# Layer norm with a full mean matrix, and separate instruction orders for the first and last pair

**Profiler page.** How to read it: one execution, slowest core, us unless ns; L and a number is a source line. 1 busy time by engine, 2 the same in 40 slices (tenths; PEclk the granted TensorE clock), 3 DMA queues, 4 the chain that set the end, 5 groups by cost and what they waited for, 6 DMA issues and landing times.

```text
span 1034.2 us, 29123 instructions
## 1 busy us (share of the span) xinstructions
PE 964.5 (93%) x10716; PEld 605.8 (59%) x10716; DVE 790.7 (76%) x1328; ACT 793.5 (77%) x2810; POOL 688.5 (67%) x683
## 2 busy tenths in 40 slices
PE   4799999999999999999999999999999999999876
PEld 2465565656656565655757566565665656565463
DVE  4776987778777887769878798778877788785942
ACT  3795878878688786987779786887868878698751
POOL 4845895469854795658946588556984579574650
PEclk9898999999999999999999999999999999999998
DMA  6000000000000000000000000000000000000000
GB/s 198 2 2 1 2 2 2 12 2 2 12 3 12 2 2 12 3 12 2 12 1 3 12 2 12 2 12 1 3 11 3 12 2 2 12 3 2 2 12 11
DMA packets 14935, 10.65 MB, mean 10 GB/s; under 512 B 3491, under 2 KB 14029, under 8 KB 14797
## 3 DMA queue, kind: packets, MB, share of 16 engines
q1 hardware_dynamic: 10572, 6.70, 2.2%
q10 hardware_dynamic: 4224, 2.10, 0.7%
HBM read 6.69 MB, written 2.10 MB: 9 GB/s over the span
## 4 chain that ended last, share of the span: by engine, by line
PE 49%; POOL 24%; ACT 11%; issue 9%; DVE 6%; DMA 0%; POOLq 0%; SPq 0%; DVEq 0%; ACTq 0%
PE ps L1093 8%; ACT PROB L605 8%; POOL AN L513 7%; POOL PROB L520 7%; POOL AN L494 7%; PE ps L1016 6%; PE ps L1067 5%; PE ps L973 5%; PE ps L1050 4%; PE ps L931 3%; PE ps L1100 2%; PE ps L964 2%; PE ps L937 2%; PE ps L1085 2%; PE ps L944 2%
## 5 line engine op out<-in xcount | busy, mean ns | idle before, releaser
L520 POOL TENSOR_TENSOR PROB<-PROB,RSUM 128x1024 f32<-128x1024 f32 x160 | 301.5, 1895 | 171.7 <-DVE RSUM L794 171.7
L605 ACT ACTIVATE PROB<-ps,NMAX 128x128 f32<-128x128 f32 (+1 forms) x1024 | 387.4, 428 | 36.5 <-DVE NMAX L781 30.9
L605 ACT ACTIVATION_READ_ACCUMULATOR PROB<-ps,NMAX 128x1 f32 x1024 | 246.7, 242 | 0.0
L781 DVE TENSOR_REDUCE NMAX<-ps 128x8 f32<-128x1024 f32 (+1 forms) x160 | 193.3, 1217 | 51.1 <-PE ps L973 34.4
L1016 PE MATMUL ps<-CONST,PROB 128*128 128x128 f32 x1280 | 188.2, 280 | 10.9 <-POOL PROB L520 5.8
L1016 PEld LDWEIGHTS ps<-CONST,PROB 128*128 128x128 f32 x1280 | 144.1, 142 | 70.8 <-issue 57.9
L494 POOL TENSOR_TENSOR AN<-AN,T 128x1024 f32<-128x1024 f32 x64 | 151.2, 2362 | 8.8 <-DVE AN L759 8.8
L931 PE MATMUL ps<-WQKV,H 128*128 128x512 f32 x256 | 125.7, 614 | 9.1 <-DVE PT L789 7.1
L612 ACT ACTIVATE PT<-ps 128x512 f32<-128x512 f32 x160 | 95.7, 603 | 47.5 <-PE ps L1016 45.2
L789 DVE COPY PT<-ps 128x512 f32<-128x512 f32 x160 | 108.0, 679 | 22.8 <-PE ps L1016 21.8
L513 POOL TENSOR_TENSOR AN<-AN,NN 128x1024 f32<-128x1024 f32 x64 | 121.7, 1902 | 4.4 <-POOL NN L508 0.4
(11 more groups left out here) (121 smaller groups left out, 1551.0 us busy)
## 6 DMA issues: line engine op xcount, KB each, us to landing
X<-in_L_attn_input SPq DMA_DIRECT2D x8, 256.0 KB, 2.8
out<-OUT ACTq DMA_DIRECT2D x8, 256.0 KB, 2.2
WQKV<-in_L_ffn_wqkv SPq DMA_DIRECT2D x2, 768.0 KB, 6.5
W<-in_L_ffn_w SPq DMA_DIRECT2D x2, 341.0 KB
KMA<-in_constants SPq DMA_DIRECT2D x1, 640.0 KB, 5.7
WO<-in_L_ffn_wo SPq DMA_DIRECT2D x2, 256.0 KB
CONST<-in_constants SPq DMA_DIRECT2D x1, 322.0 KB, 3.1
W<-in_L_ffn_w SPq DMA_DIRECT2D x4, 64.0 KB
```

The costliest lines, as they stand in the source:

```text
L520: pool.tensor_tensor(p, p, RSUM[:, r, 0:2 * heads, None].to_broadcast([P, 2 * heads, 1024 // (2 * heads)]), ALU.mult).then_inc(shares_read ...
L605: ins = act.activation(p, b[:, c], ACT.Exp, bias=NMAX[:, r % 4, one], accum_out=SUM[:, r % 4, one])
L781: dve.tensor_reduce(NMAX[:, double_slot(i, k) % 4, 0:2 * heads], b[:, :].rearrange("p (h k) -> p h k", h=2 * heads), AX_X, ALU.max, negate ...
```

**Old kernel.**

| | us |
|---|---|
| median of 3 (lowest to highest) | 1038.85 (1036.62 to 1040.3) |
| profiled execution, its own time | 1036.02 |
| span of its trace | 1034.2 |
| PE busy | 964.5 (93%) |
| ACT busy | 793.5 (77%) |
| DVE busy | 790.7 (76%) |
| POOL busy | 688.5 (67%) |
| chain that ended last: PE / POOL / ACT / issue / DVE | 49 / 24 / 11 / 9 / 6% |

**Computes.**

```python
xn = layernorm(x)                           # x: [16, 256, 128] f32
x + attention(xn) + ffn(xn)                 # attention: rotary, 16 heads of 8, causal
# ffn: two layers, each
h = shift_token(x); q, k, v = split(h @ wqkv)          # 8 heads of 64
q, k = rotary_xpos(l2norm(q) * qs, l2norm(k) * ks)
x = x + local_attention(q, k, v) @ wo                  # windows of 64
h = shift_token(x)
mu, var = h.mean(-1), h.var(-1)
h = (h - mu) / sqrt(var + 1e-5) * lg + lb              # the layer norm that changes
a, g = split(h @ w1 + b1)
x = x + (a * gelu(g)) @ w2 + b2
```

**Modification.** The matrix of means grows from one column to 128x128, so that one product leaves the variance of each token on every partition, and the spreading product goes. The Newton step then works on 512 columns on all partitions. The folding of biases and scales into the weights moves from the first layer norm to the first output of the first attention. The first and the last pair get tables of their own, and the table of the other pairs is a new one. In the set-up the attention weights are loaded after the first projection's, and they are turned after the first projection; VectorE's and ScalarE's waits for constants move behind the first statistics. The shifted copy of the input is written ahead of the plain one and has its own semaphore. The tables are cut here to a few lines.

```diff
-PERIOD = 16451
+PERIOD = 16478
 TIMES = {
-    "load": (0,),
-    "proj_qk": (5288, 6300, 7079, 9010, 19421, 19801, 20690, 21420),
-    "var": (17294, 26107),
-    "store": (41081,),
+    "load": (18625,),
+    "proj_qk": (23579, 24418, 25935, 27109, 37929, 38645, 39253, 39698),
+    "var": (35763, 44271),
+    "store": (63043,),
+}
+FIRST = {
+    "load": (0,),
+    "proj_qk": (17611, 19860, 23239, 25309, 37718, 37870, 38843, 39411),
+    "var": (35413, 44258),
+    "store": (56947,),
+}
+LAST = {
+    "load": (18715,),
+    "proj_qk": (23612, 24402, 25705, 27109, 117835, 120803, 131008, 142107),
+    "var": (86795, 244447),
+    "store": (282944,),
 }
...
+def stands(name, i, k, turns):
+    table = FIRST if i == 0 else LAST if i == turns - 1 else TIMES
+    return i * PERIOD + table[name][k]
...
-        MEAN = sb("MEAN", [P, 1])
+        MEAN = sb("MEAN", [P, P])
-        HGUESS, HHALF, HRSTD = sb("HGUESS", [P, TILES]), sb("HHALF", [P, TILES]), sb("HRSTD", [P, TILES])
+        HGUESS = sb("HGUESS", [P, N])
...
+            sp.dma_start(WQKV[:, 0, :], wqkv[0]).then_inc(projection_loaded, 16)
             for n, w in enumerate((wq, wk, wv, wo_a)):
-                sp.dma_start(WA[:, n, :], w).then_inc(first_loaded, 16)
-            sp.dma_start(WQKV[:, 0, :], wqkv[0]).then_inc(projection_loaded, 16)
+                sp.dma_start(WA[:, n, :], w).then_inc(attention_loaded, 16)
...
-            pool.wait_ge(first_loaded, ALL_FIRST)
+            pool.wait_ge(first_loaded, 16)
...
                 elif name == "evac_x":
-                    act.activation(XT[:, :], b[:, :], ACT.Copy)
                     act.activation(H0[0:64, i % 2, :, 0:T], bt[0:64], ACT.Copy)
-                    act.activation(H0[64:P, i % 2, :, 1:T + 1], bt[64:P], ACT.Copy).then_inc(empties("turn_x", i), 1)
+                    act.activation(H0[64:P, i % 2, :, 1:T + 1], bt[64:P], ACT.Copy).then_inc(shifted_ready, 1)
+                    act.activation(XT[:, :], b[:, :], ACT.Copy).then_inc(empties("turn_x", i), 1)
...
                 elif name == "guess_h":
-                    act.activation(b[:, 4:8], b[:, 0:4], ACT.Ln, bias=EPS_C[:, 0:1]).then_inc(hvar_ln, 1)
+                    act.activation(HGUESS[:, :], b[:, :], ACT.Ln, bias=EPS_C[:, 0:1]).then_inc(hvar_ln, 1)
-                    act.activation(b[:, 8:12], b[:, 4:8], ACT.Exp, scale=-0.5)
-                    act.activation(HGUESS[:, :], b[:, 4:8], ACT.Exp, scale=-0.5).then_inc(hrstd_guess, 1)
+                    act.activation(HGUESS[:, :], HGUESS[:, :], ACT.Exp, scale=-0.5).then_inc(hrstd_guess, 1)
...
                 elif name == "unit_x":
+                    if i == 0:
+                        first_constants()
+                        rotation_tables()
+                        turned_weights()
...
                 elif name == "newton_h":
-                    dve.scalar_tensor_tensor(out=HHALF[:, :], in0=b[:, 8:12], scalar=-0.5, in1=HGUESS[:, :], ...)
-                    dve.scalar_tensor_tensor(out=b[:, 16:20], in0=b[:, 0:4], scalar=EPS, in1=HHALF[:, :], ...)
-                    dve.scalar_tensor_tensor(out=HRSTD[:, :], in0=b[:, 16:20], scalar=1.5, in1=HGUESS[:, :], ...)
-                elif name == "norm_h":
-                    dve.tensor_tensor(HC_[:, :], b[:, :], HC_[:, :], ALU.mult).then_inc(empties("spread", i, k), 1)
+                    dve.scalar_tensor_tensor(out=b[:, :], in0=b[:, :], scalar=EPS, in1=HGUESS[:, :], ...)
+                    dve.scalar_tensor_tensor(out=b[:, :], in0=b[:, :], scalar=-0.5, in1=HGUESS[:, :], ...)
+                    dve.tensor_tensor(HC_[:, :], HC_[:, :], HGUESS[:, :], ALU.mult).then_inc(hrstd_step, 1)
+                    dve.scalar_tensor_tensor(out=HC_[:, :], in0=b[:, :], scalar=1.5, in1=HC_[:, :], ...)
...
                 elif name == "var":
-                    for t in range(TILES):
-                        ins = pe.matmul(b[:, t:t + 1], HSQ[:, tokens(t)], MEAN[:, :], start=True, stop=True)
-                elif name == "spread":
-                    for t in range(TILES):
-                        ins = pe.matmul(b[:, tokens(t)], HRSTD[:, t:t + 1].to_broadcast([P, P]), IDENT, start=True, stop=True)
+                    pe.matmul(b[:, :], MEAN[:, :], HSQ[:, :], start=True, stop=True).then_inc(fills("var", i, k), 1)
```

More of the change, by code:

```diff
@@ new lines @@
+    "load": (18625,),
+    "stats": (18896,),
+    "guess_x": (19668,),
+    "unit_x": (20477,),
+    "residual": (36252,),
+    "rotate": (20493,),
+    "turn_x": (20909,),
+    "evac_x": (21292,),
+    "turn_rx": (23951,),
+    "evac_rx": (24029,),
+    "q_a": (27901,),
+    "k_a": (25082,),
+    "evac_qa": (28385,),
+    "v_a": (31258,),
+    "evac_va": (31651,),
+    "mask_k": (26112, 27117),
+    "proj_qk": (23579, 24418, 25935, 27109, 37929, 38645, 39253, 39698),
+    "proj_v": (24675, 25389, 28063, 28198, 38764, 38807, 39644, 40040),
@@ new lines @@
+    "square": (23942, 24425, 26353, 27186, 38409, 38820, 39298, 39911),
+    "sines": (24383, 24821, 27378, 28934, 38671, 39100, 39629, 40323),
+    "cosines": (24492, 25166, 27518, 29034, 38825, 39177, 39820, 40503),
+    "evac_v": (25890, 26082, 28620, 29284, 38930, 38984, 39676, 40614),
+    "sums": (24206, 25386, 26777, 27831, 38652, 38980, 39600, 40220),
+    "add_sines": (25372, 26238, 28058, 30799, 38993, 39309, 39826, 40532),
+    "scale": (25819, 27578, 29801, 30820, 39239, 39825, 40355, 41307),
@@ new lines @@
+    "clamp": (24403, 26277, 28575, 29717, 38765, 39205, 39733, 40525),
+    "guess": (24649, 26482, 28678, 30113, 38803, 39299, 40043, 40629),
+    "newton": (25672, 26545, 28989, 30591, 38820, 39393, 40085, 40819),
+    "turn_k": (26073, 27797, 29868, 30941, 39357, 39928, 40471, 41405),
+    "turn_q": (26354, 27856, 30055, 30963, 39619, 40018, 40567, 41413),
+    "evac_k": (26397, 28084, 30212, 31003, 39483, 40032, 40698, 41573),
+    "evac_q": (26397, 28002, 30352, 31203, 39660, 40052, 40687, 41625),
@@ new lines @@
+    "scores": (29584, 29725, 31719, 32377, 33402, 33442, 34253, 34265, 34947, 35721, 37699, 37853, 26814, 30722, 30921,
+        31464, 39820, 40520, 40874, 41846),
+    "maxima": (30198, 30363, 32480, 32816, 33644, 34120, 34646, 34906, 35740, 36327, 37971, 38318, 27131, 30905, 31037,
+        31855, 39847, 40803, 41147, 42004),
+    "exps": (30486, 30673, 32606, 33601, 33914, 34288, 34927, 35225, 36286, 36551, 38712, 39182, 27162, 31186, 31855,
+        32418, 40064, 40842, 41437, 42117),
+    "invert": (30917, 30929, 33298, 33748, 34376, 35147, 35651, 35746, 37718, 38350, 39269, 39462, 27666, 31192, 32376,
+        32986, 40493, 41198, 41960, 42387),
@@ new lines @@
+    "normalise": (30938, 31338, 33387, 34298, 35008, 35584, 36058, 36425, 38603, 38705, 40250, 40531, 28707, 31870,
+        32864, 33013, 40747, 41389, 42036, 42517),
+    "turn_lo": (31078, 31794, 33704, 34392, 35333, 36138, 37409, 37456, 38875, 39615, 40296, 40628, 28904, 32435,
+        32894, 33704, 40994, 41707, 42166, 42558),
+    "turn_hi": (31322, 31892, 33865, 34782, 35942, 36372, 38442, 38856, 39067, 39807, 40372, 40702, 30207, 32703,
+        33175, 33787, 41148, 41881, 42435, 42860),
@@ new lines @@
+    "evac_lo": (31478, 32397, 34017, 34880, 36082, 36201, 37698, 37968, 39067, 40015, 40442, 40772, 29092, 32924,
+        33738, 33781, 41303, 42022, 42207, 42876),
+    "evac_hi": (31742, 32401, 34175, 35018, 36226, 36740, 38501, 38992, 39437, 40164, 40537, 40836, 30412, 33117,
+        33396, 33877, 41472, 42124, 42816, 43039),
+    "values": (32488, 32681, 35086, 35955, 36244, 36927, 38961, 39051, 40226, 40258, 41034, 41076, 30810, 33507, 33948,
+        34107, 42064, 42159, 42967, 43167),
@@ new lines @@
+    "evac_oa": (32934, 36370, 37741, 39727, 40419, 41244),
+    "evac_ob": (31536, 33875, 34208, 34405, 42452, 42336, 43289, 43403),
+    "proj_a": (44028,),
+    "add_att": (45150,),
+    "wo": (34840, 43515),
+    "add_wo": (35348, 43627),
+    "centre": (35577, 43652),
+    "copy_h": (35757, 44245),
+    "var": (35763, 44271),
+    "guess_h": (36133, 44375),
+    "newton_h": (36292, 44960),
+    "up": (36405, 36800, 36610, 45641, 46034, 45663),
+    "gelu": (36842, 37285, 37033, 46011, 46234, 46160),
@@ new lines @@
+    "hid": (37218, 37502, 37253, 46033, 46460, 46243),
+    "down": (37614, 46783),
+    "add_down": (37804, 47300),
+    "final": (51163,),
+    "final_add": (51267,),
+    "store": (63043,),
+}
+FIRST = {
+    "load": (0,),
+    "stats": (4763,),
+    "guess_x": (7530,),
+    "unit_x": (11021,),
+    "residual": (35248,),
+    "rotate": (14191,),
+    "turn_x": (12707,),
+    "evac_x": (16697,),
+    "turn_rx": (18816,),
+    "evac_rx": (20963,),
+    "q_a": (21083,),
+    "k_a": (22763,),
+    "evac_qa": (22710,),
+    "v_a": (29518,),
+    "evac_va": (30454,),
+    "mask_k": (23876, 27072),
+    "proj_qk": (17611, 19860, 23239, 25309, 37718, 37870, 38843, 39411),
+    "proj_v": (20231, 22253, 25539, 27901, 38121, 38381, 39107, 40046),
+    "square": (18647, 22277, 24392, 27344, 37791, 38342, 38889, 39632),
```

(194 more changed lines are left out.)

112 lines of the change are left out of this document (27 added, 85 removed).

**After the run.** Change in run time: +0.67%.

The changed kernel takes 1044.78 us (median of 5, 1043.34 to 1044.85) against 1036.62 us (1034.97 to 1040.3) before on the same chip: ratio 1.0067, 95% interval 1.005 to 1.0085, so 0.67% slower. (The 1038.85 us ahead of the prediction were the median of the first three of the five executions before.) The span of its profiled execution is 1043.1 us against 1034.2.

The account below looks back on a forecast made before the run. TensorE was taken to bound the middle, busy 290.69 of 300 us, with slack on the other engines. The terms summed as 1038.85 - 17 - 4 - 3 = about 1015 us, with 998 to 1034 us holding 8 times in 10.

Parts of the forecast that it names:

- matmul saved: In the 16 layer norms, variance and spreading products go and one centring-shaped product comes: 18.4 us less on TensorE, counted as 17.
- the start: At the kernel's start, the new order waits only for input and constants and forms rotation tables while VectorE idles: 4 us gained.
- the end: At the kernel's end, the last pair's own order can lay its attention under the layer-norm chain: 3 us, least certain term.
- stay as full: In the middle, TensorE's queue stays as full, so matmul time taken out of every layer norm shows almost whole.
- The added steps: In the layer norms, some 28 us more VectorE and about 10 us more ScalarE work; nothing charged in the middle.
- the way to the slower side: In the middle, TensorE waits for VectorE and GpSimd, share about 94%, over 30 us lost, about 1046 us; slower chance 0.11.
- the 97%: TensorE's share in the middle before the change, busy 290.69 of 300 us from 200 to 500 us.

**Why the prediction was wrong.**

The prediction was 1015 us, 2.3% under the 1038.85 us that it started from, by three terms: 17 us of matmul saved, 4 us at the start, 3 us at the end. Nothing was charged for the middle, where TensorE's queue was taken to stay as full. It came out 0.67% slower, because TensorE waits more: in each pair of the middle it has 1.7 us less to do, but idles 7.6 us instead of 3.8, so that a pair takes 124.5 us instead of 122.5.

The larger part of these waits comes with the new steady order of steps. With the new tables and set-up and the old layer norm (its spreading step at the better of two places tried) TensorE idles 6.0 us in a pair, which takes 124.4 us, and the kernel 1.0072 times the time before; the change has 1.0067. With the new order and the new layer norm, but three of the four wide VectorE operations left out, it still idles 6.9 us. The smaller part is the wide Newton step: leaving out those three operations shortened the pair by 1.0 us, the stretch behind the sixth pair's last add by 4.8 us and the span from 1043.1 to 1033.8 us. Neither half of the change pays alone: the new layer norm in the old order lengthened a pair by 5.0 us (1074.77 us), the new order with the old layer norm by 1.9, both together by 2.0. The new order is what the longer layer norm needs, and its price eats what the matmul saved.

- **The matmul saved: the mechanism was right, the size too large.** The records of the variance and spreading products (35.5 us) less 17.1 for the product that replaces them gave 18.4 us, and 17 were counted for 3% of idle time (3% off is 17.8). TensorE's whole busy time fell by 13.4 us, 1.7 us a pair. Records of matmuls in a row overlap, so their sum is more than the time that they hold the engine: before, the eight records of one layer norm's variances filled 1.05 us, though their mean of 247 ns would make 1.98. The Trainium skill, "Perfetto Trace Analysis", section "Identifying the Most-Contended Engine", warns that matmul busy share is no good measure of headroom, since pipelined instructions look smaller in the trace. No run here shows that; what this trace shows is the other side, a sum of records that is too large.
- **The added steps "stand behind other TensorE work, so I charge nothing": this step failed.** The amounts were right, 25.6 us more on VectorE (forecast 28) and 11.4 on ScalarE (10). But a share of near 80% says nothing of what an engine is doing when TensorE needs it. With the old order kept and only the layer norm and set-up new, the kernel took 1074.77 us: at a layer norm TensorE had 1.7 us of steps to lay under a chain of ScalarE and VectorE operations of 4.3 us, waited 2.8 and 2.2 us in a pair, and ran slower behind the first of them (`up` 6.94 instead of 5.42 us, mean granted clock 0.78). With three of the four wide operations taken out the old order took 123.3 instead of 127.5 us a pair.
- **The queue did not "stay as full": this premise failed with it.** The order had to be changed for the longer chain. In one pair the old order lays 1.7 and 2.2 us of other TensorE steps between the two variance products and the wait for the chain, the new one 2.8 and 4.2 us, and 1.4 us of waiting are left at `up`. The price is paid elsewhere: other waits of TensorE sum to 5.6 us a pair, against 3.6 before, in twelve places instead of seven. The prediction had named this as the way to the slower side, a share of 94% in the middle for 1046 us, and gave it a chance of 0.11; measured were 281.24 of 300 us (93.7%) and 1044.78 us. The mechanism was the named one, the near hit in time partly luck: it set 30 us of waiting against 24 gained, and in the whole run TensorE idled 22.3 us more and had 13.4 us less to do. The sum kept the 97% as if it belonged to the work. It is a property of the order, and the diff replaced the order.
- **The start was right in size, but not by the set-up alone.** 4 us were forecast for it; the first pair's last add, which writes its output, comes 4.3 us earlier. The set-up does bring the first projection forward, from 12.76 to 9.89 us. But with the same set-up and the middle pairs' table for the first pair too, that projection starts at 9.94 us and the pair's last add comes only 0.5 us earlier than before. Most of the 4.3 us needs the first pair's own table, which this term did not count: in part luck.
- **The end was wrong.** 3 us of gain were forecast, from attention laid under the last pair's layer norms; from the sixth pair's last add to the end the kernel takes 4.4 us more. From 928 us on, TensorE waits 6.1 us at `up` for the wide Newton step, 4.4 of them at once; before, it waits 2.1 us there for the results of the old layer norm. With three of the wide operations left out the stretch from the sixth pair's add to the end took 221.1 instead of 225.9 us, with the old layer norm in the new order 223.2, and before 221.5, so most of the loss is the longer chain's. The last pair's own table does gain: with the middle pairs' table in its place (and in the first pair's) the end took 1.5 us longer.

What stays open is why the new steady order makes more waits. They are seen only as a list of short ones, and none was taken away by itself. Most are waits for a PSUM bank; the table that sets the order of the steps chooses the banks too, and no run took the two apart. Nor was an order tried that is made for the chip's own durations.

**What to carry to other kernels.**

Where a fixed order of steps keeps an engine 97% busy, that figure belongs to the order; a change that comes with a new order has to be timed apart from it, by crossing old and new of both. Replacing narrow steps and a matmul by wide steps pays only if the engine that saves has work of its own to lay under the longer chain, at the end of the run too, so count that chain and the steps between its ends in the queue. Look at what bank the chain holds, too: with the old order kept, a step that needs none of the chain's data waited 2.8 us for its PSUM bank.

**What the runs showed of the hardware.**

The wide multiply of the Newton step with both inputs in SBUF has no fixed time. VectorE's timeline after, at two places:

```profile
156.11 1.22 DVE L998 TENSOR_TENSOR HC<-HC,HGUESS 128x512 f32<-128x512 f32 x1
...
828.73 0.68 DVE L998 TENSOR_TENSOR HC<-HC,HGUESS 128x512 f32<-128x512 f32 x1
```

GpSimd's timeline after, the operations before them:

```profile
154.89 1.90 POOL L675 TENSOR_TENSOR PROB<-PROB,RSUM 128x1024 f32<-128x1024 f32 x1
...
826.41 1.90 POOL L675 TENSOR_TENSOR PROB<-PROB,RSUM 128x1024 f32<-128x1024 f32 x1 [0.69 <-DVE RSUM L954]
```

It took 1.22 us where GpSimd's multiply still ran for 0.68 us of it (to 156.79), and 0.68 us where that had ended at 828.31. All sixteen fit: six with 0.67 or 0.68 us of overlap took 1.21 or 1.22 us, five with 0.25 or 0.26 us took 0.80 or 0.81, and five with none 0.68 or 0.69. The three wide operations with a PSUM input took 691 to 700 ns in the mean, the second of them 0.70 us each time, eleven times with a GpSimd operation running all through it and three times with none. The Trainium skill, "GPSIMD Engine Reference", section "Specifications", says that GpSimd shares its SBUF interfaces with VectorE and that VectorE instructions with two SBUF inputs contend for them; this trace agrees, with 0.5 us in that case.
